# Last pair's du, its copies and the second half's sends in another order over three engines

**Trace summary.** The page is one execution under the profiler, slowest core; times in us unless marked ns, Lnnn a source line. Parts: engine busy times, 40 slices in busy tenths (PEclk is TensorE's granted clock), DMA queues, the critical chain, the costliest instruction groups (busy, mean ns, idle before and its releaser), DMA issues.

```text
span 144.3 us, 3588 instructions
## 1 busy us (share of the span) xinstructions
PE 124.1 (86%) x1045; PEld 87.2 (60%) x1045; DVE 97.6 (68%) x269; ACT 90.5 (63%) x380; POOL 92.1 (64%) x146
## 2 busy tenths in 40 slices
PE   5989999999995999999999679998799999996000
PEld 5878524556652866556588557676688877865000
DVE  4948559897869878698888757667166656673021
ACT  0322899999979759799895225565267767754100
POOL 6988879999896010972795358677746656556400
PEclk9999999999999599999999968999999999999755
DMA  3649996789997000010111222114533211511042
GB/s 83 166 140 314 194 280 205 285 277 277 284 346 208 7 0 5 0 55 23 39 37 25 56 57 74 37 60 105 152 91 106 75 41 36 153 40 39 0 145 75
DMA packets 13357, 16.56 MB, mean 115 GB/s; under 512 B 2197, under 2 KB 12057, under 8 KB 13242
## 3 DMA queue, kind: packets, MB, share of 16 engines
q1 hardware_dynamic: 10009, 13.27, 30.5%
q0 software_dynamic: 1632, 2.24, 6.3%
q10 hardware_dynamic: 1696, 0.82, 1.9%
HBM read 13.31 MB, written 9.59 MB: 159 GB/s over the span
## 4 chain that ended last, share of the span: by engine, by line
PE 70%; DVE 7%; DMA 7%; issue 5%; ACT 4%; POOL 2%; SPq 1%; POOLq 0%; DVEq 0%
PE ps_s L1324 10%; PE ps_t L1337 9%; PE ps_t L1496 7%; PE ps_m L1355 6%; PE ps_s L1474 4%; PE ps_s L1476 4%; PE ps_s L1475 3%; PE ps_s L1320 3%; DMA x_nat<-in_x_dram 3%; POOL y_lines L659 2%; PE ps_s L1502 2%; ACT probs L765 2%; DMA w_nat<-y_lines 2%; PE ps_s L1444 2%; PE ps_t L1487 2%
## 5 line engine op out<-in xcount | busy, mean ns | idle before, releaser
L765 ACT ACTIVATE probs<-ps_s,neg_max 128x128 f32<-128x128 f32 x128 | 45.7, 418 | 4.6 <-DVE neg_max L895 4.5
L659 POOL DMA_INDIRECT y_lines<-w_nat,x_tiles x24 | 23.8, 992 | 14.1 <-ACT w_nat L823 7.2
L765 ACT ACTIVATION_READ_ACCUMULATOR probs<-ps_s,neg_max 128x1 f32 x128 | 32.2, 259 | 0.0
L895 DVE TENSOR_REDUCE neg_max<-ps_s 128x4 f32<-128x512 f32 x32 | 20.8, 686 | 8.8 <-PE ps_s L1324 8.7
L652 POOL DMA_INDIRECT sorted_du<-pay,place_i x16 | 15.8, 988 | 6.5 <-issue 3.2
L1496 PEld LDWEIGHTS ps_t<-w_sb,hiddenT 128*128 128x128 f32 x100 | 13.6, 190 | 8.2 <-issue 6.0
L1496 PE MATMUL ps_t<-w_sb,hiddenT 128*128 (+1 forms) x100 | 16.8, 291 | 2.0 <-ACT hiddenT L818 1.8
L1324 PE MATMUL ps_s<-k_slot,qT 32*128 32x512 f32 x64 | 18.0, 640 | 0.0
L1337 PE MATMUL ps_t<-ident,probs 128*128 128x128 f32 x128 | 17.8, 284 | 0.0
L1108 DVE SCALAR_TENSOR_TENSOR cond_w_sb<-cond_w_sb,ps_s 128x256 f32<-128x256 f32 x25 | 10.4, 418 | 10.6 <-ACT cond_w_sb L811 10.5
L811 ACT ACTIVATE cond_w_sb<-ps_s 128x256 f32<-128x256 f32 x25 | 9.6, 384 | 12.6 <-PE ps_s L1476 12.4
(11 more groups left out here) (269 smaller groups left out, 249.9 us busy)
## 6 DMA issues: line engine op xcount, KB each, us to landing
sorted_du<-blank_rows SPq DMA_DIRECT2D x1, 5850.0 KB, 23.1
w_nat<-in_L_ffn_W_dram SPq DMA_DIRECT2D x2, 1024.0 KB, 8.5
x_tiles<-sorted_du SPq DMA_DIRECT2D x25, 65.0 KB, 1.8
w_nat<-y_lines SPq DMA_DIRECT2D x3, 256.0 KB, 3.1
x_nat<-in_x_dram SPq DMA_DIRECT2D x2, 256.0 KB, 3.6
cond_w_sb<-in_L_cond_W_dram SPq DMA_DIRECT2D x6, 64.0 KB, 2.6
y_lines<-w_nat,x_tiles POOLq DMA_INDIRECT x24, 2.4
out_dram<-x_nat SPq DMA_DIRECT2D x3, 128.0 KB
```

The costliest lines, as they stand in the source:

```text
L659: pool.indirect_dma_start(out=y_lines, out_offset=bass.IndirectOffsetOnAxis(ap=x_tile(t)[:, D:D + 1].bitcast(I32), axis=0), in_=y_tile(t), ...
L765: last = nc.scalar.activation(probs[:, n % 3, i, :], ps_s[z][:, T * i:T * i + T], ACT.Exp, bias=neg_max[:, z, i:i + 1], accum_out=row_sum[ ...
L895: nc.vector.tensor_reduce(neg_max[:, n % 2, QC * i:QC * i + QC], s_bank(n, i).rearrange("i (c j) -> i c j", c=QC), AX, ALU.max, negate=True)\
```

**Starting point.**

| | before |
|---|---|
| median of 3 runs | 144.9 us (144.65 to 146.94) |
| the profiled execution's own time | 146.11 us |
| its span | 144.3 us |
| PE busy | 124.1 us (86%) |
| DVE busy | 97.6 us (68%) |
| ACT busy | 90.5 us (63%) |
| POOL busy | 92.1 us (64%) |

**Computes.**

```python
# x: (8, 128, 128), one category of 64 and three coefficients for each of the 8 batches
h  = x @ cond_W[category] + cond_b[category]
q, k, v = h @ Wq.T + bq, h @ Wk.T + bk, h @ Wv.T + bv        # 16 heads of 8, rank-32 maps on q and k
y  = causal_softmax(q_lr @ k_lr.T / sqrt(32)) @ v
x  = x + y @ Wo.T + bo
du = zX * laplace_along_d(x) + zY * laplace_along_tokens(x) + zR * x * (1 - x)
top2, idx = top_k(du @ Wg, 2); p = softmax(top2)             # 8 experts, hidden 256
out = x + sum_k p[k] * (silu(du @ W1[idx[k]]) * (du @ W2[idx[k]])) @ W3[idx[k]]
```

**Change tried.** VectorE makes unit 3's du right after its last attention product, ahead of the tables and of pair 2's ranking, and the sum along the channels of unit 4 before pair 2's places. ScalarE instead of GpSimd makes the second copies of du of units 2, 3 and 4. Pair 3's transposes and their copy stand ahead of expert tile 1; its ranking and its places stand between `silu` and `gate_hidden` of tiles 1 and 2. GpSimd splits W1 and W2's third quarter after the first unit's channel terms, so the last two quarters both follow. TensorE runs four idle transposes instead of two after `turn_x(0)`, and reads expert 1's number before tile 0's product. In each expert product the matmul with x's rest is the third instead of the second, and only it waits for the rest.

```diff
 # gpsimd
             add_output_bias(1)
+            channel_terms(0)
             split_w12(2)
-            channel_terms(0)
             split_w12(3)
...
             channel_terms(3)
-            repeat_du(2)
             channel_terms(4)
-            repeat_du(3)
             carry_gates(2)
             send_tokens(2)
-            repeat_du(4)
             carry_gates(3)
             send_tokens(3)
...
 # scalar
+            def repeat_du(u):
+                act.wait_ge(du_done, u + 1)
+                nc.scalar.activation(pay[:, batches(u), 1, 0:D], pay[:, batches(u), 0, 0:D], ACT.Copy).then_inc(pay_du, 1)
...
             copy_invT(4)
+            repeat_du(2)
             copy_duT(2)
             first_residual(4)
+            repeat_du(3)
             tanh_gap(2)
             round_x(0)
             round_x(1)
             tanh_tile(0)
+            copy_duT(3)
             round_x(2)
             for t in range(1, TILES + 2):
                 if t < TILES and t != FIRST:
                     tanh_tile(t)
                 if t == 1:
-                    copy_duT(3)
+                    repeat_du(4)
...
 # vector
             norm_y(4)
+            diffuse_along(3)
+            diffuse(3)
             count_first()
             what_first_leave()
             rank_experts(2)
             rest_of_x(0)
+            diffuse_along(4)
             find_places(2)
             rest_of_x(1)
-            diffuse_along(3)
-            diffuse(3)
-            diffuse_along(4)
             diffuse(4)
...
                 silu(t)
-                gate_hidden(t)
                 if t == 1:
                     rank_experts(3)
                 if t == 2:
                     find_places(3)
+                gate_hidden(t)
...
 # tensor, expert_up(t, e)
                 if j == 0:
-                    pe.wait_ge(x_lo, g + 1)
+                    pe.wait_ge(x_hi, g + 1)
...
                 mm(uv_bank(t), duT_hi[:, g % 2, j, :], w_hi, start=True, stop=False)
-                mm(uv_bank(t), duT_lo[:, g % 2, j, :], w_hi, start=False, stop=False)
-                mm(uv_bank(t), duT_hi[:, g % 2, j, :], w_lo, start=False, stop=True).then_inc(uv_done, 1)
+                mm(uv_bank(t), duT_hi[:, g % 2, j, :], w_lo, start=False, stop=False)
+                if j == 0:
+                    pe.wait_ge(x_lo, g + 1)
+                mm(uv_bank(t), duT_lo[:, g % 2, j, :], w_hi, start=False, stop=True).then_inc(uv_done, 1)
...
 # tensor
             turn_x(0)
-            keep_busy(2, late_bank)
+            keep_busy(4, late_bank)
             positions(2)
             turn_x(1)
+            experts[1] = load_expert(1)
             expert_up(0, experts[0])
             turn_x(2)
-            experts[1] = load_expert(1)
+            transpose_du(3)
...
-                if t == 1:
-                    transpose_du(3)
```

**Forecast.** An in-order chain through PE and DVE, with GpSimd's sends as cap: 0.6 + 1.0 + 0.5 = 2.1 us up to the second half, 0.5 behind, about 2.4 us reaching the end; 142.5 us, 8 in 10 between 141.0 and 144.6.

**Effect.** The kernel now needs 2.1% less time.

The ratio of after to before is 0.979 (95% interval 0.972 to 0.986), which is 3.1 us of the 144.9 us of before, give or take 1.0 us; whether it is over 2% the interval leaves open. The ratio takes the executions that the clock disturbed least. Over ten executions of each the medians are 143.9 us and 146.6 us; the mean granted clock of an execution, 0.90 to 0.97, goes with its time in both kernels. This mean also counts the end of the span, behind TensorE's last matmul, where the clock is at half in every trace (0.50 from 136 to 144 us before, from 132 to 140 us after).

A forecast was written before the change was run, and what follows sets the result against it.

The forecast's parts named there:

- First expert matmul about 0.6 us earlier: At the first expert matmul: moving unit 3's du ahead removes most of its 1.66 us wait; start near 83.1 us.
- pair 2's routing would slide about 0.5 us: On VectorE: pair 2's routing work now stands behind the du, so its places end near 83.1 us instead of 82.6.
- Half of the stretch at half clock behind the wait goes, about 1 us: Expert matmuls up to 87.1 us: with two more transposes filling the gap, about half the slow stretch may go, about 1 us.
- Pair 2's sends near 83.5 us, since GpSimd no longer copies du first: GpSimd's sends of pair 2: start near 83.5 us instead of 85.04, as GpSimd no longer copies du first.
- Pair 3's sends earlier because its transposes, copy and ranking move up: GpSimd's sends of pair 3: start near 89.5 to 90 us instead of 91.52, its transpose, copy and ranking all moving up.
- x's rest third, about 0.5 us up to the second half (the tiles that need all sends) and 0.5 us in it: Expert products: the rest as third matmul hides most of a 0.4 to 0.6 us DVE step, on the chain at second-half start.
- The split's move is worth nothing: GpSimd's split, moved from before to after the first pair's terms, only takes the next one's place: nothing.
- GpSimd's queue caps the gain at 2.4 us: Eight sends and eight returns before the return at 107.52 us, which had 2.16 us slack; about 2.4 us reaches the end.
- The strongest way to the other side, ranking and places between silu and gate holding TensorE: Tiles 1 and 2: if they hold PE 1.5 us each, slow stretch kept, time ends near 145.5 us; no separate chance given.

**Why the prediction was right, and where a step of it failed.**

Distances below are counted in each trace from the start of GpSimd's edge copy for unit 3, its first instruction for that unit (77.17 us before, 76.72 us after); single traces are compared in this way.

The main cause of the gain is the du of batch 6, unit 3's, which VectorE now makes ahead of pair 2's ranking instead of behind its places. The first expert matmul overwrites the bank that this du is read from; it waited 1.66 us for it, and GpSimd's first send stood behind it too. With the du put back late (and the copies of du on GpSimd in both kernels) the wait came back, the first send started 1.92 us later, TensorE's clock fell behind the pause, and the time rose from 142.9 to 145.3 us in the median; the last return of a tile came 2.46 us later. The second cause is the matmul on x's rest as the third of three: with it second again the last return came 1.70 us later than in a trace that differs from it, from the edge copy on, in this order alone. Against them stands the split of W1 and W2, whose move cost 0.80 us: with it alone moved back the kernel took 140.5 to 140.7 us at a mean clock of 0.971 to 0.975, where the changed kernel took 141.5 to 142.1 us at 0.969 to 0.971.

The forecast was 142.5 us (141.0 to 144.6) and the direction and size held: the ratio of 0.979 puts 144.9 us at 141.8 us. The steps behind it held less well:

- First expert matmul about 0.6 us earlier: undersized, 0.96 us by the distance from the edge copy. It was right that pair 2's routing would slide about 0.5 us (0.44 us measured); the matmul gained more because of VectorE's work only pair 2's ranking, and no longer its places and the rests of x, now stands ahead of it.
- Half of the stretch at half clock behind the wait goes, about 1 us: the size held, though not the share. In the profiled executions the clock there was 0.57 before and 1.00 after, so all of the stretch was gone, and a second trace of the kernel before, in which the clock did not fall at that place, was 0.90 us shorter there. The reason given, that two more idle transposes fill the gap, is not borne out: with four of them and the du put back late the clock was still at 0.62 behind the wait, and the first matmul stood 6.78 us behind the edge copy, against 6.58 us with two. Taking the wait away removes the pause; but since the clock did not fall behind it in every trace, the one trace of the changed kernel without a fall does not prove by itself that the clock stays up.
- Pair 2's sends near 83.5 us, since GpSimd no longer copies du first: the size held (82.86 us in the trace, 1.73 us nearer to the edge copy), the reason failed. With the copies of du back on GpSimd the first send started 6.15 us after the edge copy, as with them on ScalarE (6.14 us). What moved it is that the du, and so its copy, is ready before the places are.
- Pair 3's sends earlier because its transposes, copy and ranking move up: the sends came earlier (2.2 us by the same distance), the reason failed. With pair 3's routing put back they started at the same 12.17 us after the edge copy. They follow pair 2's sends and the gates behind these; the routing has about 0.2 us of slack there.
- x's rest third, about 0.5 us up to the second half (the tiles that need all sends) and 0.5 us in it: undersized. It measured 0.72 us and 0.98 us.
- The split's move is worth nothing: failed. It took the next split's place, as said, but the next one then followed at once. VectorE's two sums, 0.52 us by themselves, took 3.11 us instead of 2.32 us, and everything behind them was 0.80 us later at full clock. The Trainium skill, "SBUF — State Buffer", section "Who interferes with whom", says that a VectorE instruction with two SBUF inputs contends with a GpSimd instruction that reads SBUF, that the lock on the shared ports is exclusive, and that issue order decides who blocks. By that rule the first sum waits for the subtraction and the second for the rounding; the trace agrees, with the second sum at 45.77 to 46.89 us beside the rounding at 45.62 to 46.73 us. The kernel before had the same wait behind one subtraction, as its trace shows:

```profile
43.21 2.38 POOL L607 TENSOR_TENSOR w_lo<-w_nat,w_hi 128x1024 fp32r<-128x1024 f32 x1
...
43.67 2.32 DVE L954 SCALAR_TENSOR_TENSOR du_part<-side_sum,coef_rows,react_x 128x128 f32<-128x128 f32 x2
```

- GpSimd's queue caps the gain at 2.4 us: failed. The return at 107.52 us is tile 7's (counted from 0), with seven returns before it and not eight, and after the change GpSimd still stood idle 1.81 us ahead of it. The cap did not bind; between the edge copy and the last return the two profiled executions differ by 3.37 us. Two traces without a slow stretch in that part, one of the kernel before and one of the kernel with only the split moved back, differ by 3.0 us (56.73 and 53.72 us).

The forecast thus came out near partly by luck. The early du was worth 2.46 us where 0.6 and 1.0 us were put down, and x's rest 1.70 us where 1.0 us was; against these 1.6 us stand the 0.8 us that the split cost, for which nothing was put down. With the 0.2 us that the cap had taken off, the forecast of 2.4 us would have been 3.4 us had its terms been sized as they measured; the ratio gives 3.1 us, give or take 1.0. The strongest way to the other side, ranking and places between silu and gate holding TensorE, did not come: with them put back behind the gate the last return came within 0.1 us of where it does with them ahead. Two parts of the change were not undone by themselves, the two more idle transposes and the earlier read of expert 1's number; what they are worth is not shown.

**What to carry to other kernels.**

When one buffer's last reader on another engine frees it for the next stage, put that reader first in its engine's order, even at the price of sliding the stage's own preparation; here 0.44 us of slide bought 0.96 us at the first expert matmul and 1.73 us at the first send. Between several matmuls that add into one bank, issue last the one whose operand comes last. Before moving work on GpSimd "to where it costs nothing", look at what VectorE reads from SBUF in the new place and what follows back to back. An action that moves up a step behind a queue of fixed pace, as pair 3's routing did behind four sends, brings nothing. And a single profiled execution can differ from the next by more than the change is worth, so measure between two events at one clock.

**What the runs showed of the hardware that was not expected.**

One program on one core, the kernel before, took 144.4 to 153.3 us, and its time goes with TensorE's mean granted clock (0.958 and 0.813 at the two ends). After a pause of 1.5 us at 45 us the clock was at half up to 50 us in one trace of the kernel before (0.67 from 46 to 48 us, 0.50 to 50 us, 0.97 to 52 us), for 10 us in another, and not at all with only the split moved back. With a pause of 2.3 us at the same place it fell for 17 us in one trace (the kernel with x's rest second: 0.65 from 46 to 48 us, 0.50 to 60 us, 0.69 from 60 to 66 us), for a few us in two (0.57 from 48 to 52 us in one of them), and not at all in two others. It also fell without a pause: in the kernel with the copies of du on GpSimd the clock was 0.83 from 66 to 76 us, where TensorE was busy for 10.00 of the 10 us. This is that stretch (us; busy time of TensorE, its weight loads, VectorE, ScalarE and GpSimd; then the granted clock):

```profile
66.00:76.00 10.00, 10.00 (x96) 6.46 (x97) 7.87 (x28) 8.24 (x46) 5.76 (x12) 0.83 0.11 36
```

The Trainium skill, "TensorE: Matmul & The Clock Gate", section "What's actually happening", says that the clock's monitor is free-running and does not start with the kernel. By that, the same pause can meet it differently in each execution; these traces agree as far as they go. A single trace is therefore a poor measure of such a kernel, and distances between two events at one clock are a good one: from unit 3's edge copy to the first expert matmul they were 6.58 us in both traces of the kernel before, and 5.62 or 5.63 us in all five that make the du early.

Why the kernel before never reached a mean clock above 0.958 in 42 executions, while the one with the early du and the old split did so in all four of its executions, with the same code up to 76 us, is open. That its second pause, the wait for du, gave the clock a second place to fall is in line with the traces, and so are the ten executions with the du put back late, none of which was above 0.962; but no run took that pause away from the kernel before alone.
